# Scaling all eight token batches on ScalarE instead of sharing them with GpSimd

## What was changed

The GpSimd loop over the even batches is gone. ScalarE scales batches 0 and 1 before the first layer and batches 2 to 7 between evictions, after groups 4, 8, 12, 16, 20 and 24. One semaphore takes the place of two.

```
             pool.wait_ge(step_copied, 1)
-            for b in range(0, B, 2):
-                pool.wait_ge(y2_copied, (b + 1) * K)
-                for k in range(K):
-                    ins = g.tensor_scalar(Y2T[:, b, k, :], Y2T[:, b, k, :], qsc[:, 0, 1:2], MAGIC, ALU.mult, ALU.add)
-                ins.then_inc(tokens_scaled_even, 1)
...
             def tokens_up(b):
                 a.activation(Y2T[:, b, :, :], Y2T[:, b, :, :], ID, bias=magic[:, :],
-                             scale=qsc[:, 0, 1:2]).then_inc(tokens_scaled_odd, 1)
+                             scale=qsc[:, 0, 1:2]).then_inc(tokens_scaled, 1)
...
             act.wait_ge(y2_copied, B * K)
             act.wait_ge(step_copied, 1)
+            tokens_up(0)
             tokens_up(1)
...
-                    if n * NF + f in (3, 11, 19):
-                        tokens_up(3 + 2 * ((n * NF + f) // 8))
+                    if (n * NF + f) % 4 == 3 and n * NF + f < 24:
+                        tokens_up(2 + (n * NF + f) // 4)
...
             def tokens_down(b):
-                dve.wait_ge(tokens_scaled_odd if b % 2 else tokens_scaled_even, b // 2 + 1)
+                dve.wait_ge(tokens_scaled, b + 1)
```

More of the change, by code:

```diff
@@ L244, in build @@
         step_copied = sem("step_copied")
-        tokens_scaled_odd = sem("tokens_scaled_odd")
-        tokens_scaled_even = sem("tokens_scaled_even")
+        tokens_scaled = sem("tokens_scaled")
         tokens_rounded = sem("tokens_rounded")
@@ L453, in _ @@
                 g.tensor_tensor(path[b % 2], spans[0], spans[1], ALU.mult).then_inc(path_ready, 1)
-            pool.wait_ge(step_copied, 1)
-            for b in range(0, B, 2):
-                pool.wait_ge(y2_copied, (b + 1) * K)
-                for k in range(K):
-                    ins = g.tensor_scalar(Y2T[:, b, k, :], Y2T[:, b, k, :], qsc[:, 0, 1:2], MAGIC, ALU.mult, ALU.add)
-                ins.then_inc(tokens_scaled_even, 1)
             pool.wait_ge(bias2_row, 16)
```

## What the kernel has to compute

```
def quant_act_uint8(x):
    s = max(max(x), EPS) / 255
    return clip(round(x / s), 0, 255) * s, s

def quant_linear(x, w, b):            # weights int8 per channel, bias on the grid s_in * s_w
    xq, s_in = quant_act_uint8(x)
    wq, s_w = quant_weight_int8_perchannel(w)
    return einsum('btd,fd->btf', xq, wq) + quant_bias_int32(b, s_in, s_w)

x = x + align(ctx_1024, layernorm(x))
h = relu(quant_linear(layernorm(x), w1, b1))      # 512 -> 2048
x = x + quant_linear(h, w2, b2)                   # 2048 -> 512
```

## The kernel as it stood

| | |
|---|---|
| time, median of 3 runs | 555.05 us (553.19 to 556.19) |
| span of the profiled execution | 546.1 us |
| own time of the profiled execution | not recorded apart from the three above |
| TensorE matmul busy | 384.2 us (70%) |
| VectorE busy | 431.4 us (79%) |
| ScalarE busy | 301.3 us (55%) |
| GpSimd busy | 204.0 us (37%) |
| mean granted TensorE clock | 0.803 |

### Its profile

One profiled execution on the slowest core, in us unless ns is written; L12 is line 12 of the kernel. 1 busy time (PEld: TensorE's weight loads), 2 busy tenths in 40 slices (PEclk: granted clock), 3 DMA queues, 4 the chain that ended last, 5 costly groups with the idle time before them and its releaser, 6 DMA issues.

```text
span 546.1 us, 6384 instructions
## 1 busy us (share of the span) xinstructions
PE 384.2 (70%) x1807; PEld 191.4 (35%) x1807; DVE 431.4 (79%) x1382; ACT 301.3 (55%) x408; POOL 204.0 (37%) x180
## 2 busy tenths in 40 slices
PE   2988844300022333598965999999998999999875
PEld 2654522100011111335544444444443444444322
DVE  5999985999999998699997359966677777777052
ACT  2655647600005363107778899999997994415050
POOL 2053454300005555044405400000000099999937
PEclk9989985555555555557786899999999999999968
DMA  8988842340000000023342368730002379898924
GB/s 284 359 278 155 168 70 44 134 176 1 1 0 1 0 1 0 2 117 134 134 184 67 145 278 346 307 154 0 0 0 78 95 314 379 310 384 307 365 95 154
DMA packets 33681, 82.19 MB, mean 151 GB/s; under 512 B 15366, under 2 KB 15622, under 8 KB 26742
## 3 DMA queue, kind: packets, MB, share of 16 engines
q1 hardware_dynamic: 33126, 81.90, 42.7%
q10 hardware_dynamic: 528, 0.00, 0.0%
HBM read 45.46 MB, written 36.43 MB: 150 GB/s over the span
## 4 chain that ended last, share of the span: by engine, by line
DVE 38%; PE 24%; DMA 13%; issue 10%; POOL 8%; SPq 4%; ACT 2%; ACTq 0%; POOLq 0%; DVEq 0%
PE bank L1143 21%; DVE big L853 6%; POOL w1q_store L472 5%; DMA cost_dram<-big 4%; DVE big L779 4%; DVE big L896 3%; DVE stats L905 3%; DMA big<-in_x 3%; DVE big L787 2%; DVE part L827 2%; POOL w1q_store L467 2%; DVE big L789 2%; SPq L296 2%; DVE big L813 2%; DVE big L782 2%
## 5 line engine op out<-in xcount | busy, mean ns | idle before, releaser
L1143 PE MATMUL bank<-xq_store,w1q_store 128*128 (+1 forms) x512 | 111.9, 382 | 3.7 <-DVE xq_store L953 3.7
L1180 PE MATMUL bank<-w2q_store,xq_store 128*128 128x512 bf16 x448 | 100.2, 386 | 6.4 <-DVE xq_store L981 6.1
L611 ACT ACTIVATE big<-bank,aff 128x512 f32<-128x512 f32 x128 | 96.8, 797 | 10.3 <-PE bank L1143 2.2
L467 POOL TENSOR_TENSOR w1q_store<-w1q_store,ctx_rows 128x512 f32<-128x512 f32 x32 | 51.4, 1636 | 129.6 <-DMA ctx_rows<-b_dram 128.5
L622 ACT ACTIVATE big<-big,magic,qsc 128x2048 f32<-128x2048 f32 (+1 forms) x35 | 64.8, 1936 | 48.7 <-DMA big<-h_dram 46.0
L1076 PE MATMUL bank<-walked,walk 128*128 128x1 bf16 x91 | 16.9, 186 | 95.8 <-DVE big L853 95.8
L966 DVE TENSOR_REDUCE hmax<-big x30 | 67.3, 2284 | 17.5 <-ACT big L611 17.5
L981 DVE TENSOR_SCALAR xq_store<-big 128x2048 bf16<-128x2048 f32 (+1 forms) x35 | 57.0, 1662 | 25.8 <-ACT big L622 25.8
L1143 PEld LDWEIGHTS bank<-xq_store,w1q_store 128*128 128x128 bf16 x512 | 50.4, 99 | 65.0 <-issue 5.6
L539 ACT ACTIVATE xq_store<-xq_store,magic,wsc 128x512 f32<-128x512 f32 x32 | 24.7, 814 | 78.2 <-DVE wsc L838 71.5
L1180 PEld LDWEIGHTS bank<-w2q_store,xq_store 128*128 128x128 bf16 x448 | 43.9, 99 | 62.5 <-DVE xq_store L981 9.6
(11 more groups left out here) (135 smaller groups left out, 625.1 us busy)
## 6 DMA issues: line engine op xcount, KB each, us to landing
h_dram<-big SPq DMA_DIRECT2D x16, 1024.0 KB, 3.9
big<-h_dram SPq DMA_DIRECT2D x16, 1024.0 KB, 8.2
x_dram<-big SPq DMA_DIRECT2D x8, 1024.0 KB, 3.9
w1q_store<-x_dram SPq DMA_DIRECT2D x8, 1024.0 KB, 5.3
big<-in_x SPq DMA_DIRECT2D x7, 1024.0 KB, 15.5
out<-w1q_store SPq DMA_DIRECT2D x7, 1024.0 KB, 5.0
xq_store<-in_L_ffn_w SPq DMA_DIRECT2D x2, 2048.0 KB, 15.9
xq_store<-in_L_ffn_w SPq DMA_DIRECT2D x1, 4096.0 KB, 12.7
```

Source lines behind the costliest of these rows:

```text
L467: g.tensor_tensor(XB[:, odd, q, :], XB[:, odd, q, :], b2row, ALU.add).then_inc(x2_biased, 1)
L611: a.activation(H[:, n % 4, f, :], bank[(f + 4) % 8][:, :], ACT.Relu, bias=aff[:, 1, f:f + 1], scale=aff[:, 0, f:f + 1]).then_inc(hidden_re ...
L1143: last = t.matmul(bank[(f + 4) % 8][:, :], W1[:, k, f * P:f * P + P], tokens(k), start=(k == 0), stop=(k == K - 1))
L1180: last = t.matmul(bank[4 * odd + q][:, :], HQ[:, odd, f, q * P:q * P + P], W2[:, f, :], start=(f == 0), stop=(f == NF - 1))
```

## Measured

Change in run time: +0.73%.

The changed kernel takes 556.84 us (median of 11 runs, 555.67 to 561.16); the kernel before took 553.19 us over its own 11 runs. The ratio is 1.0073 (95% interval 1.0046 to 1.0099), so the change costs 4.0 us (2.5 to 5.5); the two medians lie 3.65 apart. The forecast of 559.0 us started from 555.05, the median of three runs of the kernel before, which came out at 553.19 over 11. So it is the difference that is compared; the time itself lies just under the forecast's range, which begins at 556.9. GpSimd is busy for 189.9 us instead of 204.0, ScalarE for 308.1 instead of 301.3, and the matmuls of TensorE for as long as before (383.2 and 384.2).

A forecast was written before the change was run, and what follows sets the result against it. The prediction took TensorE's matmuls to bound the first feed-forward layer, with VectorE's first token rounding setting its start. A later start of 1.6 us plus bank stalls of 2.4 made 4.0 us, so 559.0 us, range 556.9 to 561.2.

The forecast's parts named there:

- The scaling on GpSimd was not on the path: Before the first feed-forward layer: GpSimd loses 13.85 us of scaling, none limiting, as batch 0 was scaled long before needed.
- The start would come 1.6 us later: First layer's start: ScalarE scales batch 0 until about 300.8, rounding follows, TensorE starts near 302.2 instead of 300.59.
- A round of one scaling and four evictions would take 4.65 us against 3.5 of TensorE: First layer, six rounds: ScalarE falls behind, outlasts the lead of eight banks, and TensorE stalls 2.4 us in all.
- Nothing is made up or lost afterwards: After the stalls: eviction outpaces matmul, so no more is lost; nothing is regained, as everything behind waits for the layer's end.
- The strongest way to the other side: First layer: the banks' lead nearly absorbs ScalarE's backlog, only the later start remains: 556.7 us, within 0.5%; chance of same 0.22.
- the slow start of before: First layer's start: slow-clock matmuls, counted only as part of the mean of 0.875 us per group of four.

## Afterwards

### Why the prediction was right, and which term it left out

The change makes the kernel 4.0 us slower (ratio 1.0073, 1.0046 to 1.0099), against a forecast of 4.0 us. Two causes carry it, and both lie in the first layer: its first matmul comes 1.7 us later, because batch 0 is now scaled behind ScalarE's last copies, and TensorE then waits three times, 2.4 us in all, for banks that ScalarE hasn't evicted. These are the two terms of the forecast; that it agrees to the tenth is luck, as the interval is 3 us wide and the profiles put the terms at 1.7 to 2.2 and about 2.8 us rather than 1.6 and 2.4. With batch 0 alone moved to ScalarE, the kernel took 2.5 us more than before (0.8 to 4.2); with all batches on ScalarE but the scalings placed so that the banks last, the waits vanished and 2.1 us (0.2 to 4.1) were left.

- *The scaling on GpSimd was not on the path, and its 13.85 us give nothing back.* This held. Without GpSimd beside it the small VectorE steps that work out the layer's scales and biases ran faster, as the forecast allowed, but VectorE then stood idle for 5.41 us until batch 0 had been scaled.
- *The start would come 1.6 us later.* It came 1.7 us later (9.35 us after the step size instead of 7.65). In a second execution of both kernels it was 2.2 us (9.85 and 7.66): the start now follows ScalarE's last copies, which come sooner or later after the step size, while before it followed the end of those small VectorE steps.
- *A round of one scaling and four evictions would take 4.65 us against 3.5 of TensorE, and the eight banks would run out.* The rounds took 4.63 us, and TensorE waited ahead of groups 25, 29 and 33 (a group is four matmuls into one bank); the sum of it was put at 2.4 us and the idle times add up to 2.39. With eleven extra matmuls that kept TensorE busy in the gap before the layer, the changed kernel ran the whole layer at the full clock in 113.57 us, against 110.7 at the pace of its unhindered part: the waits cost about 2.8. They are no matter of GpSimd or of the start: with batch 0 back on GpSimd the layer began 2.3 us earlier than before the change, had the same three waits of 2.37 us, and the kernel was no faster than before (ratio 1.0010, 0.9982 to 1.0037).
- *Nothing is made up or lost afterwards.* From the layer's end to the end of the span it took 133.6 us before and 133.5 after, but 132.6 and 134.6 in a second execution of each. No gain shows; a loss or gain of a microsecond there would not stand out from this scatter.
- *The strongest way to the other side*, that the banks' lead swallows nearly all of the backlog, did not come about; that is what the three waits show. It takes another placing of the scalings to bring it about, and even then the later start is left.

What the sum left out is a longer stretch at TensorE's low clock. It took the slow start of before as given. In the windows view of the kernel before (stretch, length, busy time of PE, PEld, DVE, ACT and POOL, granted clock, DMA share and rate) the layer begins at 300.59 and the clock is up again about 2.5 us later:

```profile
300.00:301.00 1.00, 0.41 (x2) 0.17 (x3) 0.62 (x2) 0.79 (x1) 1.00 (x2) 0.50 0.00 0
303.00:304.00 1.00, 1.00 (x5) 0.45 (x4) 0.21 (x1) 0.56 (x2) 1.00 (x2) 0.90 0.00 0
```

In that of the changed kernel, whose layer begins at 305.33, it takes about 4 us:

```profile
308.00:309.00 1.00, 1.00 (x4) 0.32 (x3) 0.00 (x0) 0.15 (x2) 0.00 (x0) 0.50 0.00 0
309.00:310.00 1.00, 1.00 (x5) 0.43 (x4) 0.00 (x0) 0.75 (x1) 0.00 (x0) 0.81 0.00 0
```

0.50 is the lower of the two levels, 1.2 GHz, and a matmul then takes 0.43 us instead of 0.22. The length of the gap ahead of the layer alone doesn't explain the difference: TensorE stood idle for 5.1 us after the change (from 300.30 to its first matmul at about 305.36) and 3.7 before, but with batch 0 back on GpSimd it was 1.0 us, and the low clock cost 2.3. With the eleven extra matmuls in the gap the layer started at the full clock and took 2.0 us less. The low clock cost 1.2 and 1.6 us in two executions of the kernel before, and 2.0 and 2.7 in two of the changed one. The Trainium skill, "TensorE: Matmul & The Clock Gate", section "What's actually happening", says that the number of slow matmuls at a start varies between runs of the same kernel; the second executions agree, by 0.4 us before and 0.7 after.

So the profiles put the loss at 5.3 us and 6.1 us between the step size and the layer's end, more than the 4.0 us of the timed runs, whose interval ends at 5.5. Part of the gap is this clock, which differs from execution to execution; how much of it belongs to the change stays open, and so does what makes up the rest.

### What to carry to other kernels

An engine that evicts for TensorE can take on other work for nothing only as long as the lead in banks lasts: add up rounds of its work against rounds of matmuls, and see whether the backlog passes the lead before the rounds end. The total doesn't decide, the spacing does: the same six scalings cost 2.4 us of waits four groups apart and none when one stood before the first eviction and the others five or six groups apart. The first piece of work in front of a stage belongs on an engine that is free at that moment, even if it is the slower one there: GpSimd took 2.73 us for batch 0 and ScalarE 2.1, and yet the layer began 5.34 us after the step size with batch 0 alone on GpSimd, and 9.55 with batch 0 alone moved to ScalarE. In the first of these GpSimd was also silent early enough to speed up VectorE, but the three waits took the gain back. No run joins that start with the other placing of the scalings; if no wait came there, an estimate from these runs (5.34 + 110.7 + 2.3 at the low clock) puts the layer's end 118.3 us after the step size, against 119.6 in the kernel before.

### What the runs showed of the hardware

Small operations of VectorE took about four times as long while GpSimd scaled beside them. Before the first layer eleven such steps on 128 x 16 elements work out its scales and biases; the last eight took 0.62 to 0.65 us beside GpSimd and 0.17 to 0.18 without, while the RECIPROCAL ahead of them took 0.25 both times. One of the eight, in the timeline of the kernel before:

```profile
294.65 0.65 DVE L941 TENSOR_SCALAR aff<-aff 128x16 f32<-128x16 f32 x1
```

The same step after the change, with GpSimd silent:

```profile
297.15 0.17 DVE L934 TENSOR_SCALAR aff<-aff 128x16 f32<-128x16 f32 x1
```

With batch 0 on GpSimd (four operations, 0.68 us each) and all other batches on ScalarE, the steps change from 0.62 to 0.17 us as GpSimd ends, at 294.05 + 2.73 = 296.78:

```profile
294.05 2.73 POOL L457 TENSOR_SCALAR big<-big,qsc 128x512 f32<-128x512 f32 x4 [15.54 <-DVE qsc L931]
...
296.17 0.62 DVE L940 TENSOR_TENSOR aff<-aff 128x16 f32<-128x16 f32 x1
296.83 0.17 DVE L941 SCALAR_TENSOR_TENSOR aff<-aff 128x16 f32<-128x16 f32 x1
```

A step of 0.17 us thus took nearly as long as one operation of GpSimd. The Trainium skill, "SBUF — State Buffer", section "Who interferes with whom", says that the two engines share a pair of ports, and that where a VectorE instruction uses it, whichever of the two comes first holds it for its whole instruction while the other is blocked; the 0.65 beside the 0.68 us agree with that. ScalarE's scalings showed nothing of the kind: the one at 298.70 us in the kernel before took 2.09 us with GpSimd at work, those of the changed kernel 2.08 to 2.19 without.
